# Two-layer graph attention on 8 cores: own passes cut by half groups, and a reordered chain for the last unit

### What is the reference?

```
x: 8192 x 64, adj: 8192 x 8192 of 0/1 (sparse)
layer 0: wh1 = x a[:64];  wh2 = x a[64:];  e = leaky_relu(wh1 + wh2.T, 0.2)
         p = softmax(where(adj > 0, e, -9e15));  x = layernorm(x + relu(p @ x))
layer 1: h = x W;  e = leaky_relu(h a1 + (h a2).T, 0.01)
         p = softmax(where(adj > 0, e, -1e12));  x = layernorm(x + elu(p @ h))
```

### What does the change do?

Own passes are cut in half groups: group 6's first half (two steps) becomes a pass of its own behind unit 7, and the last own pass has six steps. The masks in the two queues of VectorE and in ScalarE's get an order each. The last unit and the last own pass have their minus pieces first in the order of the sums. In the last unit's chain only one mask is left; its inverse root is a root on ScalarE, a reciprocal and one Newton step, with a table load for the root and one for the exponential; v is made ahead of h. All of its minus parts are made by GpSimd and all of its plus parts by VectorE (before, ScalarE made three casts among them). The isolated nodes' sum of layer 1 is copied by ScalarE and applied by GpSimd, which adds it to the minus product in place of VectorE's predicated copy.

```diff
-OWN_SETS = ((0, 1), (2, 3), (4,), (5,), (6, 7))
-OWN_AFTER = (2, 4, 5, 6)
+OWN_SETS = ((0, 4), (4, 8), (8, 10), (10, 12), (12, 13), (13, 16))
+OWN_AFTER = (2, 4, 5, 6, 7)
+PASS_PIECES[-2:] = [HALF_PIECES[1][::-1], PIECES[2:] + PIECES[:2]]
-LAST_MASKS = [t for i in range(EARLY_OWN) for t in (FINAL - AHEAD + i, FINAL + i)] \
-    + [*range(FINAL - AHEAD + EARLY_OWN, FINAL), *range(FINAL + EARLY_OWN, FINAL + AHEAD)]
+SIGN_ORDER = [*BEFORE, FINAL - 4, FINAL, FINAL - 3, FINAL + 1, FINAL - 2, FINAL - 1, FINAL + 2, FINAL + 3, *BEHIND]
+MINUS_ORDER = [*BEFORE, FINAL, FINAL + 1, FINAL - 4, FINAL - 3, FINAL + 2, FINAL - 2, FINAL - 1, FINAL + 3, *BEHIND]
+PLUS_ORDER = [*BEFORE, FINAL, FINAL - 4, FINAL + 1, FINAL - 3, FINAL - 2, FINAL + 2, FINAL - 1, FINAL + 3, *BEHIND]
...
+            minus_parts(LAST_UNIT)
...
-            pool.wait_ge(plus_scaled, 1)
-            pool.tensor_tensor(num[:, :, :], num[:, :, :], sums_1[:, 0, :, :], ALU.add).then_inc(sums_added, 1)
+            pool.wait_ge(sum_kept, 2)
+            pool.tensor_tensor(sums_1[:, 1, :, :], wide(own_alone[:, :], FE), wide(sums[1][:, :], FE, 1), ALU.mult)\
+                .then_inc(alone_added, 1)
+            pool.wait_ge(alone_added, 1)
+            pool.tensor_tensor(sums_1[:, 0, :, :], sums_1[:, 0, :, :], sums_1[:, 1, :, :], ALU.add)\
+                .then_inc(alone_added, 1)
+            pool.wait_ge(alone_added, 2)
+            pool.wait_ge(minus_scaled, 1)
+            pool.tensor_tensor(tmp[:, :, :], tmp[:, :, :], sums_1[:, 0, :, :], ALU.add).then_inc(sums_added, 1)
...
+            nc.scalar.activation(warm[:, :], ones[:, 0:1], ACT.Sqrt)
+            copy_first(LAST_UNIT)
...
+            act.wait_ge(variance_made, 1)
+            nc.scalar.activation(small[:, 3, bs], small[:, 2, bs], ACT.Sqrt).then_inc(deviation_made, 1)
+            nc.scalar.activation(warm[:, :], ones[:, 0:1], ACT.Exp)
             group_exps(LAST_UNIT)
...
+            for t in BEHIND:
+                sign(t)
...
-            mean_square(bs)
-            inverse_root(*rows_root(bs))
-            keep_h(GROUPS - 1, 1)
-            exponents_of_unit(u)
-            make_minus(FINAL + AHEAD + 1)
-            make_plus(FINAL + AHEAD + 1)
+            link(nc.vector.reduce_sum(small[:, 0, bs], o[:, bs, :], AX.X))
+            ts(small[:, 2, bs], small[:, 0, bs], 1.0 / F, EPS, ALU.mult, ALU.add).then_inc(variance_made, 1)
+            dve.wait_ge(variance_made, 1)
+            dve.wait_ge(deviation_made, 1)
+            link(nc.vector.reciprocal(small[:, 3, bs], small[:, 3, bs]))
+            square_error(*rows_root(bs)[:3])
...
+            multiply_plus(u)
+            split_plus(u)
+            for t in BEHIND:
+                make_minus(t)
+                make_plus(t)
...
-            keep_sum(1)
-            mean_if_alone(1, sums_1[:, 0, :, :], own_alone[:, :], whole)
-
             take_own(0, OWN_PASSES - 1, stage)
             take_own(1, OWN_PASSES - 1, stage)
             dve.wait_ge(acc_free, EMPTIED[len(PASSES) - 1] + 2)
-            tt(num, stage[:, 0, :, :], wide(fac_1[:, 0, :], FE), ALU.mult).then_inc(plus_scaled, 1)
+            tt(tmp, stage[:, 1, :, :], wide(fac_1[:, 1, :], FE), ALU.mult).then_inc(minus_scaled, 1)
             take_own(2, OWN_PASSES - 1, stage)
             take_own(3, OWN_PASSES - 1, stage)
             dve.wait_ge(acc_free, EMPTIED[len(PASSES)])
-            link(tt(tmp, stage[:, 1, :, :], wide(fac_1[:, 1, :], FE), ALU.mult))
+            link(tt(num, stage[:, 0, :, :], wide(fac_1[:, 0, :], FE), ALU.mult))
```

More of the change, by code:

```diff
@@ L88 @@
 STEPS = [(n, kind, g, s) for n, (kind, g) in enumerate(PASSES)
-         for s in range(STEPS0 * UNITS[g][2] // GB if kind == "rows" else GROUP_STEPS * len(OWN_SETS[g]))]
+         for s in range(STEPS0 * UNITS[g][2] // GB if kind == "rows" else (OWN_SETS[g][1] - OWN_SETS[g][0]) * HALF // SB)]
 FIRST = [min(t for t, step in enumerate(STEPS) if step[0] == n) for n in range(len(PASSES))]
@@ L132 @@
 FREED_FIRST = (GROUPS * BATCHES) % ADJ_SLOTS
-JOINED = (LAST[-1] - 1,)
-EARLY_OWN = 2
-LAST_MASKS = [t for i in range(EARLY_OWN) for t in (FINAL - AHEAD + i, FINAL + i)] \
-    + [*range(FINAL - AHEAD + EARLY_OWN, FINAL), *range(FINAL + EARLY_OWN, FINAL + AHEAD)]
-ORDER = [*range(FINAL - AHEAD), *LAST_MASKS, *range(FINAL + AHEAD, len(STEPS))]
-PLACE = {t: place for place, t in enumerate(ORDER)}
+BEFORE, BEHIND = range(FINAL - AHEAD), range(FINAL + AHEAD, len(STEPS))
+SIGN_ORDER = [*BEFORE, FINAL - 4, FINAL, FINAL - 3, FINAL + 1, FINAL - 2, FINAL - 1, FINAL + 2, FINAL + 3, *BEHIND]
+MINUS_ORDER = [*BEFORE, FINAL, FINAL + 1, FINAL - 4, FINAL - 3, FINAL + 2, FINAL - 2, FINAL - 1, FINAL + 3, *BEHIND]
+PLUS_ORDER = [*BEFORE, FINAL, FINAL - 4, FINAL + 1, FINAL - 3, FINAL - 2, FINAL + 2, FINAL - 1, FINAL + 3, *BEHIND]
+SIGNS_BY, MINUS_BY, PLUS_BY = ({t: place + 1 for place, t in enumerate(order)}
+                               for order in (SIGN_ORDER, MINUS_ORDER, PLUS_ORDER))
 SCALE, ALONE, DIVIDE, CENTRE, VARIANCE, GUESS, CUBE, SQUARE, NORMALISE = 3, 5, 6, 8, 10, 11, 12, 13, 21
@@ L270, in build @@
         xt_made, xt_copied, h_made, h_copied = sem("xt_made"), sem("xt_copied"), sem("h_made"), sem("h_copied")
[L271 removed]
+        lifted, last_v_made = sem("lifted"), sem("last_v_made")
         minus_product, minus_high, minus_parts_made = sem("minus_product"), sem("minus_high"), sem("minus_parts_made")
[L273 removed]
+        variance_made, deviation_made = sem("variance_made"), sem("deviation_made")
         half_summed, pair_summed = sem("half_summed"), sem("pair_summed")
[L275 removed]
+        alone_added, minus_scaled, sums_added = sem("alone_added"), sem("minus_scaled"), sem("sums_added")
         squared, root_in, root_out = sem("squared"), sem("root_in"), sem("root_out")
@@ L321, in adjacency @@
             _, kind, g, s = STEPS[t]
[L322 to L326, removed]
+            batch, j = divmod((own_step(g, s) if kind == "own" else s) * SB, JB)
+            if kind == "own" or g == 0:
                 tile = own_adj[:, batch, j:j + SB, :]
@@ L346, in parts_of_unit, with own_step @@
             return slice(k % OWN_GROUPS * GB + block, k % OWN_GROUPS * GB + block + blocks)
+        def own_step(g, s):
+            return OWN_SETS[g][0] * HALF // SB + s
         def own_unit(g, s):
             k = own_group(g, s)
-            return k if k < WHOLE else WHOLE + (k - WHOLE) * 2 + s % GROUP_STEPS * SB // HALF
+            return k if k < WHOLE else WHOLE + (k - WHOLE) * 2 + own_step(g, s) % GROUP_STEPS * SB // HALF
         def own_group(g, s):
-            return OWN_SETS[g][s // GROUP_STEPS]
+            return own_step(g, s) // GROUP_STEPS
         def last_own_of(k):
-            return LAST[PASS_OF["own", [k in groups for groups in OWN_SETS].index(True)]]
+            return LAST[PASS_OF["own", [2 * k + 1 < halves for _, halves in OWN_SETS].index(True)]]
         def uv_of(k):
@@ L563, in _, with visits, step @@
                 .then_inc(stat_out, 1)
-            def step(*steps):
-                n, kind, g, _ = STEPS[steps[0]]
+            def visits(t):
+                n, kind, g, _ = STEPS[t]
+                pieces = range(len(PASS_PIECES[n]))
+                return pieces[::-1] if (kind, g) == ("rows", LAST_UNIT) and t < LAST[n] - 1 else pieces
+            def step(t, only=None):
+                n, kind, g, s = STEPS[t]
                 plus, minus = (plus_1, minus_1) if kind == "own" else (plus_0, minus_0)
[L569 to L573, removed]
+                wide_by = step_blocks(t)
+                if kind == "rows":
+                    pe.wait_ge(parts_ready, 2 * (s * wide_by // GB + 1))
+                if t == 0:
                     pe.wait_ge(exp_in, 1)
@@ L577, in step @@
                 pieces = PASS_PIECES[n]
[L578 to L581, removed]
+                for i in visits(t) if only is None else only:
                     which, block, blocks, bank, per_bank = pieces[i]
                     parts, cols = (plus, minus)[which], PARTS[which] * FE
[L584 to L588, removed]
-                            pe.wait_ge(minus_parts_made, own_unit(g, s) + 1)
-                    if i == 0:
-                        pe.wait_ge(masks_ready, PLACE[t] + 1)
-                    first = STEPS[t][3] * wide_by
+                    if t == FIRST[n] and n > 0:
+                        pe.wait_ge(acc_free, emptied_before(n, i))
+                    if which == 1:
+                        pe.wait_ge(minus_made, MINUS_BY[t])
+                        if kind == "own":
+                            pe.wait_ge(minus_parts_made, own_unit(g, s) + 1)
+                    else:
+                        pe.wait_ge(masks_ready, PLUS_BY[t])
+                        if kind == "own":
+                            pe.wait_ge(parts_ready, 2 * GROUPS + own_unit(g, s) + 1)
+                    first = s * wide_by
                     if kind == "own":
-                        first += OWN_SETS[g][0] % OWN_GROUPS * GB
```

(115 more changed lines are left out.)

22 lines of the change are left out of this document (2 added, 20 removed).

### What does the profiler show before the change?

The page is one execution under the profiler, slowest core; times in us unless marked ns, Lnnn a source line. Parts: engine busy times, 40 slices in busy tenths (PEclk is TensorE's granted clock), DMA queues, the critical chain, the costliest instruction groups (busy, mean ns, idle before and its releaser), DMA issues.

```text
span 856.6 us, 21883 instructions; the slowest of 8 cores (852.9 to 856.6 us)
## 1 busy us (share of the span) xinstructions
PE 723.4 (84%) x9383; PEld 693.3 (81%) x9383; DVE 640.6 (75%) x1131; ACT 672.3 (78%) x788; POOL 162.9 (19%) x222
## 2 busy tenths in 40 slices
PE   2799898878788879999798879999888999977993
PEld 0688897778678779999687868999888999976993
DVE  5999967665764557976676567886589988857897
ACT  3877787766767679889777768889888899997952
POOL 4876301002101020102010020110201202011011
PEclk9899999999999999999999999999999999999997
DMA  8999999999999999999999999999999999999800
GB/s 147 85 86 84 85 85 85 84 86 84 85 86 86 85 84 87 86 85 86 87 86 85 87 85 85 85 86 86 85 87 86 87 85 86 84 88 81 75 4 12
DMA packets 21120, 71.00 MB, mean 83 GB/s; under 512 B 3616, under 2 KB 3744, under 8 KB 20896
## 3 DMA queue, kind: packets, MB, share of 16 engines
q0 software_dynamic: 19008, 67.12, 94.4%
q1 hardware_dynamic: 1472, 2.36, 0.9%
q10 hardware_dynamic: 544, 0.13, 0.1%
HBM read 270.66 MB, written 0.26 MB: 316 GB/s over the span
## 4 chain that ended last, share of the span: by engine, by line
DMA 50%; PE 24%; DVE 20%; issue 4%; POOL 1%; ACT 1%; DVEq 0%; SPq 0%; POOLq 0%; ACTq 0%
DMA adj_sb<-adj_t 48%; PE acc L602 23%; DVE minus_sb L870 5%; DVE plus_sb L877 5%; DMA x_sb<-x_rows 1%; DVE stage L918 1%; DVE stage L935 1%; DVE minus L884 1%; PE acc L646 1%; DVE stage L892 1%; DVE uv L1166 0%; DVE sums L925 0%; DVE adj_sb L877 0%; DVE stage L949 0%; ACT minus_sb L750 0%
## 5 line engine op out<-in xcount | busy, mean ns | idle before, releaser
L750 ACT ACTIVATE minus_sb<-u_rows,uv 128x1024 int8<-128x1024 f32 (+1 forms) x640 | 574.7, 969 | 94.9 <-PE acc L602 84.3
L602 PE MATMUL acc<-plus,plus_sb 128*128 128x195 bf16 x4480 | 435.5, 250 | 96.4 <-DVE plus_sb L877 83.7
L602 PEld LDWEIGHTS acc<-plus,plus_sb 128*128 128x128 fp8e4 x4480 | 382.2, 98 | 120.4 <-issue 115.0
L602 PE MATMUL acc<-minus,minus_sb 128*128 128x130 f16 x4544 | 312.7, 221 | 0.9 <-DVE stage L909 0.9
L602 PEld LDWEIGHTS acc<-minus,minus_sb 128*128 128x128 fp8e4 x4544 | 286.0, 98 | 1.5 <-DVE stage L909 1.1
L870 DVE TENSOR_TENSOR minus_sb<-minus_sb,adj_sb 128x1024 int16<-128x1024 int16 x224 | 159.6, 713 | 134.5 <-DMA adj_sb<-adj_t 101.7
L877 DVE TENSOR_TENSOR plus_sb<-adj_sb,minus_sb 128x1024 int16<-128x1024 int16 x224 | 155.4, 694 | 35.1 <-PE acc L602 13.3
L420 POOL DMA_DIRECT2D adj_sb<-adj_t x108 | 55.9, 518 | 575.6 <-DVE plus_sb L877 560.9
L750 ACT ACTIVATE minus_sb<-u_rows,other_uv 128x1024 int8<-128x1024 f32 x48 | 51.8, 1142 | 8.2 <-PE acc L602 5.5
L870 DVE TENSOR_TENSOR minus_sb<-minus_sb,own_adj 128x1024 int16<-128x1024 int16 x60 | 49.1, 825 | 6.0 <-ACT minus_sb L750 3.7
L877 DVE TENSOR_TENSOR plus_sb<-own_adj,minus_sb 128x1024 int16<-128x1024 int16 x56 | 40.6, 725 | 1.7 <-PE acc L602 0.6
(11 more groups left out here) (178 smaller groups left out, 395.1 us busy)
## 6 DMA issues: line engine op xcount, KB each, us to landing
adj_sb<-adj_t POOLq DMA_DIRECT2D x108, 512.0 KB, 33.7
own_adj<-adj_t POOLq DMA_DIRECT2D x16, 512.0 KB, 35.6
adj_sb<-adj_t POOLq DMA_DIRECT2D x8, 256.0 KB, 32.2
x_sb<-x_rows SPq DMA_DIRECT2D x1, 1024.0 KB, 12.5
x_sb<-x_rows SPq DMA_DIRECT2D x1, 768.0 KB, 7.8
x_sb<-x_rows SPq DMA_DIRECT2D x1, 256.0 KB, 5.1
out<-stage SPq DMA_DIRECT2D x1, 256.0 KB, 2.9
a_row<-a_row ACTq DMA_DIRECT2D x1, 64.0 KB, 5.7
```

What stands on the lines that cost most here:

```text
L602: ins = nc.tensor.matmul(acc[:, bank + b // per_bank, place:place + cols], masks[:, j, column:column + P], parts[:, first + j, :, :].rearr ...
L750: ins = nc.scalar.activation(rows_view(t, minus_slot(t))[:, j, :], row, ACT.Sign, bias=v)
```

### How long did it take before?

| | us |
|---|---|
| median of 3 runs (lowest, highest) | 857.83 (857.31, 859.21) |
| the profiled execution's own time | 858.4 |
| its span, slowest core (all cores) | 856.6 (852.9 to 856.6) |
| PE busy | 723.4 (84%) |
| PE weight load busy | 693.3 (81%) |
| VectorE busy | 640.6 (75%) |
| ScalarE busy | 672.3 (78%) |
| GpSimd busy | 162.9 (19%) |

### What happened to the run time?

The edit hardly moved the run time (-0.33%).

| | before | after |
|---|---|---|
| median (22 runs each, lowest to highest), us | 858.18 (855.70 to 860.05) | 855.15 (853.52 to 860.51) |
| ratio of the runs, 95% interval | | 0.9967 (0.9957 to 0.9977) |
| the profiled execution's own time, us | 858.4 | 853.5 |
| its span, slowest core, us | 856.6 (core 5) | 851.7 (core 0) |
| tail, median of the 8 cores, us | 38.91 | 35.75 |

The change took 2.8 us off the time (0.0033 x 858.18; 2.0 to 3.7 by the interval). The forecast was 4.5 us. The two profiled executions lie 4.9 us apart, but the one of after is the fastest of its 22 runs; what compares well between runs is the tail, counted from the start of the last unit's last minus mask on VectorE to the end of the span. It is 38.80 to 39.39 us on the cores before and 35.46 to 35.89 after: 3.2 us less by the medians, and at least 2.9 less on every core.

A forecast was written before the change was run, and what follows sets the result against it. Adjacency arrival bounds the kernel, then a 39 us tail limited by vector chain and TensorE together. With both shortened, TensorE's 838.8 plus closing operations gives 841.3 against 845.88: 4.5 us less, 853.3 us, range 851.6 to 856.5.

The forecast's parts named there:

- both limits lie close together: In the 39 us tail: vector chain's last mask ends at 839.59, TensorE has eight own steps, 21 us; shortening one brings little.
- the new short pass is absorbed ahead: Near 731 us, TensorE busy: lag of some 6 us is made up in free time behind, deep queue keeping DMA busy.
- the opposite case: Lag starves the queue of loads, last one lands 6 us later, time 859.5 us; chance of slower 0.06.
- the vector chain loses seven small operations, 0.8 us net, and two masks: Last unit's chain: about seven root operations of near 0.2 us give way to ScalarE's root, and two masks leave.
- the forecast end of the last masks: Last unit's vector chain in the tail: last masks end near 836 us, where before the last ended at 839.59.
- TensorE becomes the limit: Tail: rows done at 822, four steps and transposes to 833, minus parts ready then, two steps and the sum to 838.8.
- the last term of the sum: Behind TensorE's end at 838.8: one reduction, a scaling and an addition, to about 841.3; before, the addition ended at 845.88.
- half a microsecond for these operations: End of the kernel: GpSimd's three operations on the sums end at much the same time and may take back this much.

### Why was the prediction right in its direction, and short in its last step?

The kernel became 2.8 us faster (ratio 0.9967, 0.9957 to 0.9977), inside the range of 851.6 to 856.5 us; 4.5 us were forecast. The main cause is that two limits which stood close together in the last 39 us were moved at once: TensorE lost two of the eight mask steps that it had to do after the last adjacency had landed (before, it had only 1.0 us free in the 25.3 us up to its last product), and the last unit's vector chain lost masks and half of its root. With the cut of the passes alone the kernel took 0.9999 of the time before, with all the rest alone 1.0017, with both 0.9967 and, on another chip, 0.9962. The tail, counted from the last unit's last minus mask to the end, says the same: 38.9 us before, 38.2 with the cut alone, 39.5 with the rest alone, 35.8 with both.

- It was forecast that both limits lie close together and that shortening one alone would bring little. Right, and shown by those two runs: with the rest alone VectorE waited 2.98 us for TensorE; with the cut alone TensorE waited 3.04 us for the last unit's plus parts. The run with the cut alone shows it less purely than its time says. Behind that wait the granted clock fell to about 0.5 on seven of eight cores, which the forecast did not name; on the core that kept its clock the cut alone brought the tail to 37.2 us, 1.7 less than before, and even that is little more than half of what both brought.
- It was forecast that the new short pass is absorbed ahead, while the queue of loads keeps DMA busy. Right in the outcome: the last unit's last minus mask began no later than before (medians of the cores 814.6 us, before 815.4), and the DMA share stayed at 1.01 to 1.03 up to 800 us. So the opposite case, a starved queue and a last landing 6 us later, did not come about. VectorE's waits for adjacency from 600 us on fell from 15.5 us (core 5 before) to 6.5 (core 0 after). The free time is used up by it, though: in the 20 us from 760 us TensorE was busy for 18.1 to 20.0 us on the eight cores, before for 14.3 to 17.4, and from 794 us to the tail (core 0) the chain of waits runs over TensorE and not the load. A loss of some tenths of a microsecond ahead of the tail cannot be excluded: the time gained 2.8 us, the tail 3.2, and the interval of the ratio is 1.7 us wide.
- It was forecast that the vector chain loses seven small operations, 0.8 us net, and two masks. Right in size: from the centred rows to v the chain fell from 3.97 to 2.36 us, of which 0.9 us is the root (ten small operations before, four and the wait for ScalarE after) and 0.7 one mask. Of the masks behind the centred rows three left, not two: eight before, five after. The load of the table for the exponential (1.28 us) ran on ScalarE while VectorE finished the root: the warm-up behind it ended at 827.69 and the exponential ran from 827.68 to 827.89, against 827.64 for the exponents, so next to no wait was added. The chain as a whole, up to the last mask, was 4.2 us shorter; the forecast end of the last masks, "near 836", was 18.3 us after the landing, and it took 17.7.
- It was forecast that TensorE becomes the limit. Wrong in its form: TensorE ended 20.6 us after the last minus mask had begun (forecast 21.1), but after a wait of 1.47 us for the first mask behind the plus parts. The vector chain was the limit there, as its four splitting operations took 2.4 us beside GpSimd's minus parts; with GpSimd kept still they took 1.5, TensorE waited 0.44 us, and so the last product came 1.0 us sooner.
- **The step that failed** is the last term of the sum: one reduction, a scaling and an addition behind TensorE's end, 2.5 us. It took 4.3 us, from 836.73 to 840.99. TensorE now delivers the minus sums first, but only at 835.17; from there VectorE is busy without a gap: two minus reductions 1.31 us, the minus scaling 1.24, both plus reductions 1.8, scaling and addition 1.4. When TensorE ended, VectorE had not begun the plus reductions. Before, two plus reductions ran while TensorE did the last minus products, and the sums were added 2.85 us after its end (843.03 to 845.88). So the new order of the last sums did not shorten this term but lengthened it by 1.4 us, and the traces of four kernels show it: from TensorE's last product to the end of the span it is 13.56 to 13.66 us on the cores before and 13.05 to 13.63 with the cut alone, both in the old order; it is 14.97 to 15.10 in the changed kernel and 14.95 to 15.05 with the rest alone, both in the new one. Some 0.5 us of it is GpSimd's addition of the isolated nodes' sums beside the minus scaling (1.24 us; 0.70 with those operations moved away, where the stretch is 14.43 to 14.53 us). The forecast named half a microsecond for these operations but left it out of its sum. The other 0.9 us goes with the order by these rows; the changed kernel with the old order, which would show it directly, was not tried.

Put together: 4.5 forecast, plus 0.5 as TensorE ended earlier, less 1.8 for the last term gives 3.2, the tail's gain.

### What carries over to other kernels?

Where two engines reach the end of a stretch close together, price a change by the pair: here each half alone measured 0.9999 and 1.0017, and both 0.9967. Read the clock before calling a half worthless, as the wait that it opens can slow the products behind it (4.2 to 5.4 us for 32 instead of 3.1). Sum the last engine's whole queue from the moment its first input is there, not the operations that follow the other engine's last product. Work handed to GpSimd was not free of charge for VectorE beside it in any of the places tried here; a place where VectorE waits anyway was not tried.

### What did the runs show of the hardware?

GpSimd at work stretches VectorE's casts from 0.30 us to 0.59 and 0.64 us, and up to 1.27 beside a long GpSimd operation; subtractions of two SBUF tiles from 0.43 to 0.63 and 1.17 us; a scaling of 128 x 520 from 0.70 to 1.24. Reductions out of PSUM do not change (1.31 us with GpSimd's sums beside them and without). By the Trainium skill, "SBUF — State Buffer", section "Who interferes with whom", an operation with two SBUF inputs contends with a GpSimd instruction that reads SBUF, a cast can contend with GpSimd, and on this chip a reduction never does; the rows agree on all three.

The same wait cost TensorE its full clock on some cores and not on others. With the cut of the passes alone all eight cores waited 3.04 or 3.05 us for the plus parts; on seven the granted clock fell to about 0.5 behind it, and 32 products took 4.2 to 5.4 us instead of 3.1; on one it stayed at 1.00. With the two GpSimd sums moved ahead of the last unit the waits were 2.30 to 2.51 us, and the clock fell on three cores of eight. No core of the changed kernel lost it behind the wait of 1.47 us. Of the kernel with the sums moved, core 6 shows (windows: stretch, us, busy of PE, PEld, DVE, ACT, POOL, granted clock, DMA share, GB/s):

```profile
797.00:800.00 3.00, 0.62 (x11) 0.44 (x8) 2.86 (x5) 3.00 (x6) 0.96 (x1) 1.00 0.67 57
800.00:802.00 2.00, 1.87 (x14) 1.79 (x15) 1.97 (x4) 2.00 (x4) 0.00 (x0) 0.62 0.58 58
802.00:804.00 2.00, 2.00 (x20) 1.97 (x19) 1.90 (x4) 2.00 (x3) 0.00 (x0) 0.52 0.40 40
804.00:806.00 2.00, 2.00 (x31) 2.00 (x29) 1.90 (x4) 2.00 (x3) 0.00 (x0) 1.00 0.10 10
```

The granted clock was 0.62 and 0.52 in the two windows behind the wait, so mostly at its lower level of 1.2 GHz, and 1.00 again from 804 us. Core 1 had a wait of the same 2.51 us and kept 1.00; its sixteen products took 1.54 us. The same kernel can thus meet the same gap with or without a fall of the clock.
